# Feed-forward up and gate: sixteen plain tiles, or two plain tiles and seven pairs of tiles by seven half products

**Profile.** How to read it: one execution, slowest core, us unless ns; L and a number is a source line. 1 busy time by engine, 2 the same in 40 slices (tenths; PEclk the granted TensorE clock), 3 DMA queues, 4 the chain that set the end, 5 groups by cost and what they waited for, 6 DMA issues and landing times.

```text
span 396.0 us, 5183 instructions; the slowest of 8 cores (394.6 to 396.0 us)
## 1 busy us (share of the span) xinstructions
PE 388.8 (98%) x1902; PEld 295.4 (75%) x1902; DVE 257.1 (65%) x377; ACT 221.4 (56%) x387; POOL 73.7 (19%) x97
## 2 busy tenths in 40 slices
PE   8999999999999999999999999999999999999994
PEld 7888878888888888888888788889887844444443
DVE  3456994768988886889867638797626432224463
ACT  5579588787777688667569436444312432223300
POOL 1087921303503403234001000000003100000011
PEclk9999999999999999999999999999999999999999
DMA  8989543602675444062081721344000000000011
GB/s 199 286 292 323 175 97 108 218 4 87 187 222 170 132 122 144 2 187 80 17 248 29 225 68 55 106 126 140 0 2 0 2 0 2 1 2 0 0 55 53
DMA packets 12410, 41.24 MB, mean 104 GB/s; under 512 B 1376, under 2 KB 1632, under 8 KB 12256
## 3 DMA queue, kind: packets, MB, share of 16 engines
q1 hardware_dynamic: 12384, 40.90, 34.5%
HBM read 39.85 MB, written 1.05 MB: 103 GB/s over the span
## 4 chain that ended last, share of the span: by engine, by line
PE 95%; issue 2%; DVE 1%; DMA 1%; ACT 0%; POOLq 0%; POOL 0%; SPq 0%; DVEq 0%
PE work L492 45%; PE state L492 24%; PE state L737 14%; PE work L744 5%; PE work L512 3%; PE state L512 3%; DMA raw_vk<-w_vk 1%; PE work L710 1%; PE work L553 0%; DVE x_own L1048 0%; DVE y L1308 0%; ACT y L1005 0%; DVE stats L1311 0%; ACT w_kv L788 0%; ACT yT L1010 0%
## 5 line engine op out<-in xcount | busy, mean ns | idle before, releaser
L492 PE MATMUL state<-kv_parts 128*128 128x512 f32 x336 | 83.6, 393 | 0.0
L492 PEld LDWEIGHTS state<-kv_parts 128*128 128x128 f32 x336 | 62.3, 188 | 12.8
L1069 DVE TENSOR_TENSOR kv_parts<-t,kv_parts 128x512 fp32r<-128x512 f32 x56 | 44.5, 801 | 23.1 <-ACT kv_parts L858 17.5
L737 PE MATMUL state<-yT,codes 128*128 128x512 f16 (+1 forms) x352 | 57.4, 321 | 0.0
L737 PEld LDWEIGHTS state<-yT,codes 128*128 128x128 fp8e4 x352 | 29.2, 98 | 26.3
L851 ACT ACTIVATE t<-t,rest 128x512 f32<-128x512 f32 x33 | 23.8, 720 | 22.9 <-DVE t L1128 22.9
L492 PE MATMUL work<-w_t,x_odd 128*128 128x512 f32 x144 | 35.6, 389 | 0.0
L492 PE MATMUL work<-w_kv,x_even 128*128 128x512 f32 x138 | 33.5, 390 | 0.0
L492 PEld LDWEIGHTS work<-w_t,x_odd 128*128 128x128 f32 x144 | 27.0, 188 | 5.6
L1298 DVE SCALAR_TENSOR_TENSOR h<-silu_u,ffn_scale,state 128x512 f32<-128x512 f32 x16 | 12.0, 747 | 29.5 <-PE state L737 27.5
L492 PEld LDWEIGHTS work<-w_kv,x_even 128*128 128x128 f32 x138 | 25.8, 188 | 5.3
(11 more groups left out here) (163 smaller groups left out, 651.3 us busy)
## 6 DMA issues: line engine op xcount, KB each, us to landing
rows<-x_rows SPq DMA_DIRECT2D x14, 512.0 KB, 7.2
x_raw<-x_pairs SPq DMA_DIRECT2D x12, 512.0 KB, 7.8
stage_r<-w_ffn SPq DMA_DIRECT2D x10, 512.0 KB, 7.0
stage_e<-w_ffn SPq DMA_DIRECT2D x8, 512.0 KB, 6.0
stage_s<-w_ffn SPq DMA_DIRECT2D x8, 512.0 KB, 5.6
stage_c<-w_ffn SPq DMA_DIRECT2D x8, 512.0 KB, 4.1
late<-w_late SPq DMA_DIRECT2D x6, 512.0 KB, 5.2
raw_vk<-w_vk SPq DMA_DIRECT2D x8, 256.0 KB, 7.3
```

The lines of the kernel that those rows point to most:

```text
L492: mm = pe.matmul(dst, lhs(a), rhs(b), start=start and n == 0, stop=stop and n == 2, skip_group_check=True)
L737: mm = pe.matmul(dst[:, cols], codes[:, which * ET + t, k * P:(k + 1) * P], yT[:, part, k, cols], start=part == 0 and k == 0, stop=part == ...
L1069: dve.tensor_tensor(parts_of(use, 1), slot32(use)[:, 0:cols], parts_of(use, 0).bitcast(F32), ALU.subtract).then_inc(lo_ready, 1)
```

**Timings so far.**

| | before |
|---|---|
| median of three runs | 397.51 us |
| profiled execution: its own time | 397.71 us |
| profiled execution: span of the slowest core | 396.0 us |
| spans of all cores | 394.6 to 396.0 us |
| TensorE (PE) busy | 388.8 us, 98% |
| VectorE (DVE) busy | 257.1 us, 65% |
| ScalarE (ACT) busy | 221.4 us, 56% |
| GpSimd (POOL) busy | 73.7 us, 19% |
| granted TensorE clock, mean of each core | 0.997 to 1.0 |

**Reference program.**

```python
xn = rms_norm(x)
q, k, v = (silu(xn @ W.T) for W in (Wq, Wk, Wv));  g = sigmoid(xn @ Wg.T)
y = layernorm(x + (causal_linear_attention(q, k, v) * g) @ Wp.T)
wu, wg, wd = (ternary_quant(W) for W in (W_up, W_gate, W_down))   # codes -1, 0, 1 times a scale
hidden = silu(y @ wu.T) * (y @ wg.T)                              # 2048 wide
out = layernorm(y + hidden @ wd.T)
```

**Modification.** The up and gate codes of two tiles and the two halves of the tokens form a product of two by two blocks, and seven products of half size replace the eight. The first two tiles keep the old way (`WHOLE`), the other fourteen go in seven groups. In the diff `first_products` issues P1 and P2 of a group, `sixth_product` P6 and `seventh_product` P7. Four sums of code blocks (`code_sum`, fp8) are made by VectorE in twelve operations between the own block's work, in the memory that k's weight parts had held. Four sums of blocks of y (`sum_y`, `high_sum`, `low_sum`) are made when y has been transposed. A group's products accumulate in three PSUM banks, with copies taken of intermediate sums by ScalarE (`kept1`, `kept6`, `kept5`) and added by VectorE. The down projection of the first two token tiles goes along with the groups, and those of the third and the fourth stand behind. Apart from that, code pieces move to earlier places, the last layer norm's epsilon is added ahead of the aggregation, and ScalarE issues the store of the last 128 columns.

```diff
...
+SUM_TILES = [slice(WHOLE, 7), slice(7, 12), slice(12, ET)]
+SUM_CHUNKS = [(which, n) for n in range(len(SUM_TILES)) for which in (0, 2, 1, 3)]
...
-    (w_kv,), (ogT, w_out) = overlay(
+    (w_kv,), (kept1, kept6, kept5, up0, silu_n), (w_out, code_sum) = overlay(
         [("w_kv", [P, 2, 2, KT, D], F32R)],
-        [("ogT", [P, 2, KT, OWN], F32R), ("w_out", [P, 2, KT, D], F32R)])
+        [("kept1", [P, D], F32), ("kept6", [P, 2, D], F32), ("kept5", [P, D], F32), ("up0", [P, 2, D], F32),
+         ("silu_n", [P, 2, D], F32)],
+        [("w_out", [P, 2, KT, D], F32R), ("code_sum", [P, 4, ET, HALF], F8)])
...
+    SETS = ((work[0], work[1], work[2]), (state[0], state[1], state[2]))
+    DOWN_BANKS = (state[3], work[3], state[0])
+    LAST_BANKS = (state[1], state[2])
+    SUM_USE = (T3, T2, T1, T4)
...
-        for done, half in zip(((out_ready, TT), (last_half_ready, 1)), LAST_PARTS):
-            sp.wait_ge(*done)
-            sp.dma_start(out[TT - 1][:, half], y32[:, TT - 1, half]).then_inc(out_stored, 16)
+        sp.wait_ge(out_ready, TT)
+        sp.dma_start(out[TT - 1][:, LAST_PARTS[0]], y32[:, TT - 1, LAST_PARTS[0]]).then_inc(out_stored, 16)
...
+        def codes_of(name, t, k):
+            cols = slice(k * P, (k + 1) * P)
+            if name == "P1":
+                return codes[:, t, cols]
+            if name == "P2":
+                return codes[:, t, 2 * P + cols.start:2 * P + cols.stop]
+            if name == "P4":
+                return codes[:, ET + t, 2 * P + cols.start:2 * P + cols.stop]
+            return code_sum[:, {"P5": 0, "P6": 1, "P7": 2, "P3": 3}[name], t, cols]
+        def y_of(name, part, k):
+            if name == "P1":
+                return yT[:, part, k, 0:HALF]
+            if name == "P2":
+                return yT[:, part, 2 + k, 0:HALF]
+            if name == "P3":
+                return yT[:, part, 2 + k, HALF:OWN]
+            return y_sum[:, part, {"P5": 0, "P6": 1, "P7": 2, "P4": 3}[name], k, :]
+        def multiply_group(g, name):
+            dst = group_bank(g, name)
+            for i, t in enumerate(tiles_of(g)):
+                for k in range(2):
+                    for part in range(2):
+                        mm = pe.matmul(dst[:, i * HALF:(i + 1) * HALF], codes_of(name, t, k), y_of(name, part, k),
+                                       start=name in ("P1", "P2", "P7") and (i, k, part) == (0, 0, 0),
+                                       stop=(k, part) == (1, 1), skip_group_check=True)
+            mm.then_inc(group_product, 1)
...
+        def down(dst, first, last, half, some, cols=slice(0, D)):
+            for t in some:
+                if t < WHOLE:
                     pe.wait_ge(hlo_ready, t + 1)
-                contract(t, work[tt][:], tt)
+                else:
+                    pe.wait_ge(lo_of[half], (t - WHOLE) // 2 + 1)
+                for tt in range(first, last):
+                    for part in range(2):
+                        mm = pe.matmul(dst[tt - first], hT[:, part, t, tt * P:(tt + 1) * P],
+                                       codes[:, 2 * ET + t, cols], start=t == 0 and part == 0, stop=t == ET - 1 and part == 1,
+                                       skip_group_check=True)
+                    if t == ET - 1:
+                        mm.then_inc(down_done, 1)
+        down_banks = [dst[:] for dst in DOWN_BANKS]
+        pe.wait_ge(y_summed, 8)
+        pe.wait_ge(yTlo_ready, TT)
+        first_products(0)
+        seventh_product(0)
+        sixth_product(0)
+        first_products(1)
+        for g in range(GROUPS):
+            pe.wait_ge(kept6_ready, g + 1)
+            if g == 0:
+                pe.wait_ge(ysum_lo, 3)
+            multiply_group(g, "P5")
+            if g == 0:
+                down(down_banks[:2], 0, 2, N0, range(WHOLE))
+            elif g + 1 < GROUPS:
+                first_products(g + 1)
+            else:
+                down(down_banks[2:], 2, 3, N1, range(0, 6))
+            pe.wait_ge(kept5_ready, g + 1)
+            multiply_group(g, "P3")
+            if g + 1 < GROUPS:
+                sixth_product(g + 1)
+            else:
+                down(down_banks[2:], 2, 3, N1, range(6, 10))
+            pe.wait_ge(gate1_ready, g + 1)
+            if g == 0:
+                pe.wait_ge(ysum_lo, 4)
+            multiply_group(g, "P4")
+            if g + 1 < GROUPS:
+                seventh_product(g + 1)
+            if g:
+                down(down_banks[:2], 0, 2, N0, tiles_of(g - 1))
+        down(down_banks[2:], 2, 3, N1, range(10, ET - 2))
+        down(down_banks[:2], 0, 2, N0, tiles_of(GROUPS - 1))
+        down(down_banks[2:], 2, 3, N1, tiles_of(GROUPS - 1))
         for dst, half in zip(LAST_BANKS, LAST_PARTS):
-            for t in range(ET):
-                contract(t, dst[:, 0:half.stop - half.start], TT - 1, half)
+            down((dst[:, 0:half.stop - half.start],), TT - 1, TT, N1, range(ET), half)
...
+        def high_sum(which):
+            act.wait_ge(y_summed, {T3: 5, T2: 6, T1: 7, T4: 8}[which])
+            act.activation(y_sum[:, 0, which].rearrange("p k t -> p (k t)"), t32[:, which, :], ACT.Copy,
+                           scale=ROW_SCALE).then_inc(ysum_hi, 1)
...
+        def keep_group(g, name, dst, done):
+            act.wait_ge(group_product, ffn_product(g, name))
...
+            act.activation(dst, SETS[g % 2][0][:], ACT.Copy).then_inc(done, 1)
+        def silu_half(g, half):
...
+            act.activation(silu_n[:, half, :], src, ACT.Silu, scale=ffn_scale[:, 0:1]).then_inc(done, 1)
+        def high_half(g, half):
+            t = tiles_of(g)[0]
+            act.wait_ge(h_of[half], g + 1)
+            act.activation(hT[:, 0, t:t + 2, half * HALF:(half + 1) * HALF], h_n[:, half, :].rearrange("p (t n) -> p t n", t=2),
+                           ACT.Copy).then_inc(hi_of[half], 1)
...
+            keep_group(g, "P5", kept5[:], kept5_ready)
+            if 0 < g < GROUPS - 1:
+                keep_group(g + 1, "P1", kept1[:], kept1_ready)
+            silu_half(g, N0)
+            silu_half(g, N1)
+            if g + 1 < GROUPS:
+                keep_group(g + 1, "P6", kept6[:, (g + 1) % 2, :], kept6_ready)
+            high_half(g, N1)
+            high_half(g, N0)
         last = y32[:, TT - 1, LAST_PARTS[1]]
         act.wait_ge(centred, 1)
         act.wait_ge(rstd2_ready, TT)
         act.activation(last, last, ACT.Copy, scale=rstd2[:, TT - 1:TT]).then_inc(last_half_ready, 1)
+        act.wait_ge(last_half_ready, 1)
+        act.dma_start(out[TT - 1][:, LAST_PARTS[1]], last).then_inc(out_stored, 16)
...
+        def sum_codes(place):
+            which, n = SUM_CHUNKS[place]
+            ts = SUM_TILES[n]
+            up, gate = codes[:, ts, :], codes[:, ET + ts.start:ET + ts.stop, :]
+            out = code_sum[:, which, ts, :]
+            if place == 0:
+                dve.wait_ge(bank_full, ORDER_FULL["k", KT - 1])
+                dve.wait_ge(piece_coded, max(coded(t) for t in range(2 * PER_MAT)))
+            if which == 0:
+                add = dve.tensor_tensor(out, gate[:, :, 0:HALF], gate[:, :, HALF:D], ALU.add, saturate=False)
+            elif which == 2:
+                add = dve.tensor_tensor(out, up[:, :, 0:HALF], gate[:, :, 0:HALF], ALU.subtract, saturate=False)
+            elif which == 1:
+                dve.wait_ge(codes_summed[0], n + 1)
+                add = dve.tensor_tensor(out, code_sum[:, 0, ts, :], up[:, :, 0:HALF], ALU.subtract, saturate=False)
+            else:
+                dve.wait_ge(codes_summed[1], n + 1)
+                add = dve.tensor_tensor(out, up[:, :, HALF:D], code_sum[:, 1, ts, :], ALU.subtract, saturate=False)
+            add.then_inc(codes_summed[which], 1)
...
+            if m == 1:
+                thresholds(2)
+            if m < KT - 1:
+                code_piece(LATE_CODES[m - 1])
         low_part(("k", KT - 1))
-        thresholds(2)
-        code_piece(LATE_CODES[0])
         for t in range(TT):
             if t < 2:
                 low_late(WG + t)
             low_part(("v", t))
+            if t == 1:
+                sum_codes(0)
             if t >= 2:
-                code_piece(LATE_CODES[t - 1])
+                code_piece(LATE_CODES[t])
+        sum_codes(1)
         scale_bank(("q", 0))
         for m in range(1, KT):
             scale_bank(("q", m))
             low_part(("q", m - 1))
-            if m > 1:
-                code_piece(LATE_CODES[m + 1])
+            if m == 1:
+                sum_codes(2)
+            else:
+                code_piece(LATE_CODES[m + 2])
         low_part(("q", KT - 1))
         for m in range(KT):
             scale_bank(("g", m))
             dve.wait_ge(kvhi_ready, m + 1)
             dve.tensor_tensor(kv[:, 1, m, :], state[m][:], kv[:, 0, m, :].bitcast(F32), ALU.subtract).then_inc(kvlo_ready, 1)
-            if m < KT - 1:
-                code_piece(LATE_CODES[m + 5])
+            if m < 2:
+                code_piece(LATE_CODES[m + 6])
```

(240 more changed lines are left out.)

**Predicted.** The prediction took TensorE to bound the kernel where the change acts, one feed-forward matmul after another. It summed 397.5 - 6.0 - 0.3 + 0.7 + 0.9 = 392.8 us, with a range of 390.8 to 396.6.

**After the run.** Change in run time: -0.72%.

The changed kernel takes 394.89 us (median of four, 394.34 to 395.70) against 397.51 us before (median of three, 397.50 to 397.67); the ratio on record is 0.9928, with a 95% interval of 0.9906 to 0.9950. Some executions of every kernel but this one, a fourth of the kernel before among them, had a lower granted clock on some cores and took 413 to 459 us, and no median here counts them. The profiled execution took 394.34 us with a span of 392.4 us (before 397.71 and 396.0).

What follows compares the result with a forecast made beforehand.

Steps and rivals of the forecast that it cites:

- Seven half products in the place of eight: Feed-forward up and gate on TensorE: 56 half-price matmuls a group, 6.04 us against 6.90, saving 6.0 us over seven groups.
- waits in the first groups: Start of the feed-forward groups: the sums of y delay the first groups by 0.5 to 1 us, entered as 0.9 us.
- The groups' work on VectorE and ScalarE: Feed-forward groups: seven VectorE operations of 0.75 us, 5.2 us a group, should hide under TensorE's round of 7.8 us.
- The twelve sums of codes: VectorE, during the own block's work: about 17.4 us; low halves may come late there, 0.7 us allowed.
- the falling behind that would have made the kernel slower: VectorE late from the late code pieces on, delaying TensorE 2 us a group: 406 us; slower by over 2% given 0.04.
- The end saves 0.3 us: Close of the kernel: the epsilon and the store save some 0.3 us; down matmuls cover the last group's chain.

**Why the prediction was right on the whole, and which step of it failed.**

The forecast was 392.8 us with a range of 390.8 to 396.6; 394.89 us were measured, 2.6 us less than before where 4.7 us less were forecast. The main cause of the gain is the seven half products, which took 4.77 us off TensorE's feed-forward stage; the main cause of the shortfall is the end of the kernel, which grew by 1.93 us.

- *Seven half products in the place of eight save 6.0 us of TensorE's time, less 0.9 us of waits in the first groups.* The mechanism held. From the first transposition of y to TensorE's last matmul the time fell from 87.12 to 82.35 us on every core, 4.77 us where 5.1 were forecast. The two terms between are 392 matmuls at 109.2 ns and not 107.8 (0.5 us) and two waits for ScalarE of 0.33 us each.
- *The groups' work on VectorE and ScalarE hides under TensorE.* It did: behind the second group TensorE had no wait.
- *The twelve sums of codes cost 17.4 us of VectorE and perhaps 0.7 us of the time.* They took 1.48 us each for 1280 elements and 1.22 us for 1024, 16.8 us. VectorE was busy 8.5 us of 10 up to the end of the stage, but the falling behind that would have made the kernel slower stayed small: two cores of eight waited, 0.40 and 0.48 us, and at the first transposition of y, not at the low halves for which the 0.7 us had been allowed. The prediction placed the first four sums in or behind a full stretch of VectorE from 260 us on; three of them ran ahead of it, from 242 to 255 us.
- *The end saves 0.3 us.* This step failed, and it is the main cause of the missing time. The prediction followed TensorE to its last matmul, found the last hidden tiles covered, and took the rest of the end over from before. But the change also moved when the down projections end. Three token tiles' sums are complete within about 1.3 us of each other; each needs 3.0 us of layer norm in VectorE's queue, and the fourth comes behind them. Before, they came 3.45 us apart and VectorE kept up. Now its last add starts 2.1 us after TensorE is done, and the time from TensorE's end to the end of the span grew from 4.91 to 6.84 us. With the third token tile finished first, so that VectorE starts 1.7 us earlier, that time was 5.09 us, and the kernel took 393.1 us, 0.9866 of the kernel before in the same series, where the change alone had 0.9928 in its own. With 1.2 us less VectorE work in those layer norms and all else as it was, it was 5.70 us. The last store's new queue and the epsilon are not the cause: put into the kernel before, they left it at 4.80 us.
- *What the forecast did not see.* Both code pieces of the last pair now stand ahead of an add, and with them a wait of 0.9 us went that TensorE had before its own block's first k tile. With this, the store and the epsilon alone the kernel before took 0.28% less (0.02 to 0.53%).

That the time fell inside the range owes something to luck. The end came out 2.2 us worse than forecast, and the work ahead of the feed-forward stage 1.6 us better on most cores (0.9 us gained where 0.7 us of loss had been allowed), so that the two misses offset each other in part.

The parts sum to 4.77 + 0.93 - 1.93 = 3.8 us. The median of the cores' spans fell by 4.0 us (395.3 to 391.3), the span of the slowest core by 3.6 us. The median time fell by 2.6 us; the slowest core of the other three executions had 392.9 to 393.7 us. In the profiled executions most of a core's lateness is there within the first 14 us, ahead of the work that the change moves; what causes it was not tried.

**What to carry to other kernels.**

When work on the critical engine shrinks or is reordered, write down when each of its results becomes complete, not only when the last one does: the engine that finishes them needs their spacing to be at least its own time for each, here 3.0 us. If several results end together at the close of a kernel, finish one early, even at no gain for the critical engine; here that alone gave back 1.75 us of the 1.93. Of the 3.0 us VectorE spent 0.67 us waiting for GpSimd; starting the next token tile's add in that gap was not tried.

**What the runs showed of the hardware.**

A stream of 256-column matmuls with new weights for each ran at 109.2 ns a matmul, and one of 128 columns at 56 ns (32 in 1.79 us, before). Half and a quarter of a 512-column matmul (3.45 us for 16) would be 107.8 and 53.9 ns, so a smaller matmul cost 1 to 2 ns more than its share of a large one, and the weight loads, 98 ns each in the trace, did not show. VectorE's sum of two fp8 tensors gains nothing from the narrow type: 1484 ns for 1280 elements and 1220 ns for 1024 make 1.03 ns an element, the same as between the float32 operations of 747 ns for 512 elements and 351 ns for 128 before. The Trainium skill, "VectorE: DVE Perf Modes", section "The TRN2 errata — SBUF-src ops pay a fixed extra latency per instruction", gives (N + 151) / 0.96 ns for a float32 `tensor_tensor`, by estimate 1491 ns for 1280 elements. The trace agrees for fp8, at 1484 ns.
